# One buffer of gathered rows for all tiles in place of two, ids loaded tile by tile, and two hardware loops

**Profiler page.** How to read it: one execution, slowest core, us unless ns; L and a number is a source line. 1 busy time by engine, 2 the same in 40 slices (tenths; PEclk the granted TensorE clock), 3 DMA queues, 4 the chain that set the end, 5 groups by cost and what they waited for, 6 DMA issues and landing times.

```text
span 137.8 us, 2247 instructions
## 1 busy us (share of the span) xinstructions
PE 108.2 (78%) x736; PEld 97.0 (70%) x736; DVE 75.1 (55%) x232; ACT 79.5 (58%) x238; POOL 78.1 (57%) x84
## 2 busy tenths in 40 slices
PE   5807995967979498784999786999696998756991
PEld 5706783655756376684999685999595998656981
DVE  1266585856859300999323999233999035992000
ACT  3216226281855693999714999525999426992222
POOL 2388787887887787778777877787775000000000
PEclk9985699999999869999999999999999999997799
DMA  3964564556459983122212221223112000000000
GB/s 55 211 189 153 193 207 150 186 166 186 157 171 262 285 260 134 49 61 58 56 39 73 62 61 39 57 57 82 44 52 57 5 1 20 0 0 0 5 0 1
DMA packets 7275, 13.23 MB, mean 96 GB/s; under 512 B 2319, under 2 KB 3383, under 8 KB 7266
## 3 DMA queue, kind: packets, MB, share of 16 engines
q1 hardware_dynamic: 4690, 7.86, 18.2%
q0 software_dynamic: 2432, 4.99, 13.4%
q10 hardware_dynamic: 144, 0.26, 1.1%
HBM read 13.10 MB, written 0.00 MB: 95 GB/s over the span
## 4 chain that ended last, share of the span: by engine, by line
PE 55%; DVE 25%; issue 9%; DMA 7%; ACT 1%; DVEq 0%; SPq 0%
PE gram L393 23%; DVE zt L182 20%; PE gram L428 17%; DMA tbl<-picked_tables 7%; PE ps L437 6%; PE gram L419 5%; DVE zt L174 4%; PE tp L406 3%; ACT part L254 0%; ACT h L320 0%; PE ps L446 0%; ACT xt L254 0%; SPq L207 0%; DVEq L72 0%; DVEq L374 0%
## 5 line engine op out<-in xcount | busy, mean ns | idle before, releaser
L246 POOL DMA_INDIRECT rows<-tbl,idx x76 | 77.2, 1016 | 26.6 <-issue 22.9
L254 ACT ACTIVATE zt<-gram 26x48 f32<-26x48 f32 (+1 forms) x160 | 37.2, 233 | 7.4 <-PE gram L419 5.3
L393 PE MATMUL gram<-hot,part 125*128 125x512 f32 x112 | 31.9, 443 | 11.8 <-issue 6.9
L393 PEld LDWEIGHTS gram<-hot,part 125*128 125x128 f32 x112 | 23.2, 214 | 19.6 <-issue 8.1
L419 PE MATMUL gram<-xt 128*125 128x104 f32 x256 | 30.4, 274 | 6.3 <-DVE zt L182 4.3
L419 PEld LDWEIGHTS gram<-xt 128*125 128x125 f32 x256 | 28.8, 189 | 7.9 <-ACT zt L254 6.8
L182 DVE COPY zt<-gram 26x48 f32<-26x48 f32 x128 | 31.1, 243 | 2.0
L428 PE MATMUL gram<-zt,w_sb 128*128 128x128 f32 x192 | 25.3, 289 | 7.0 <-DVE zt L182 7.0
L428 PEld LDWEIGHTS gram<-zt,w_sb 128*128 128x128 f32 x192 | 24.0, 204 | 7.7 <-issue 7.7
L347 DVE TENSOR_SCALAR hot<-ids_all,row_no 125x512 fp32r<-125x512 int32 x49 | 20.1, 481 | 4.8 <-DMA ids_all<-picked_ids 4.8
L254 ACT ACTIVATE part<-tbl 125x512 fp32r<-125x512 f32 x14 | 8.0, 622 | 21.2 <-DMA tbl<-picked_tables 21.2
(11 more groups left out here) (19 smaller groups left out, 26.4 us busy)
## 6 DMA issues: line engine op xcount, KB each, us to landing
tbl<-picked_tables SPq DMA_DIRECT2D x7, 500.0 KB
ids_all<-picked_ids SPq DMA_DIRECT2D x6, 256.0 KB, 19.8
w_sb<-w SPq DMA_DIRECT2D x6, 256.0 KB, 5.9
rows<-tbl,idx POOLq DMA_INDIRECT x76, 2.8
w_sb<-w SPq DMA_DIRECT2D x1, 512.0 KB, 11.7
ids_all<-picked_ids ACTq DMA_DIRECT2D x1, 256.0 KB, 5.2
found<-x_t SPq DMA_DIRECT2D x1, 256.0 KB, 22.7
zt<-x_t SPq DMA_DIRECT2D x12, 18.0 KB
```

The costliest lines, as they stand in the source:

```text
L246: pool.indirect_dma_start(rows[:, t % 2, p - AHEAD, :], None, tables[f][:, :], bass.IndirectOffsetOnAxis(ap=idx[:, t, f:f + 1], axis=0),). ...
L254: return act.activation(dst, src, ACT.Copy)
L393: last = pe.matmul(lookup_bank(k), part[0:SP_ROWS, i, n, c, :], hot[0:SP_ROWS, i, c, :], start=n == 0 and c == 0, stop=n == PARTS - 1 and ...
```

**Old kernel.**

| | before |
|---|---|
| time, median of 3 runs | 139.6 us |
| time of the profiled execution | 139.6 us |
| its span | 137.8 us |
| mean granted TensorE clock | 0.95 |
| PE busy (TensorE matmuls) | 108.2 us, 78% |
| ACT busy (ScalarE) | 79.5 us, 58% |
| POOL busy (GpSimd) | 78.1 us, 57% |
| DVE busy (VectorE) | 75.1 us, 55% |
| bytes moved by DMA | 13.23 MB |

**Computes.**

```python
# 26 tables of 1,000 to 125,000 rows x 128; ids (512, 26); r_dense_x (512, 128)
e = jnp.stack([tbl_0[ids[:, 0]], ..., tbl_25[ids[:, 25]]], axis=1)      # 512 x 26 x 128
combined = jnp.concatenate([e, r_dense_x[:, None, :]], axis=1)          # 512 x 27 x 128
interact = jnp.einsum('bfd,bgd->bfg', combined, combined)
z = interact[:, _TRIU_I, _TRIU_J]                                       # 351 pairs a sample
h = jnp.concatenate([z, r_dense_x], axis=1)                             # 479
h = jnp.maximum(h @ W_top1 + b_top1, 0.0)                               # 512
h = jnp.maximum(h @ W_top2 + b_top2, 0.0)                               # 256
y = h @ W_top3
```

**Modification.**

`rows` has one half in place of two, so gathers of a tile's block wait for the transposes of that block in the tile before; TensorE adds one to the five transpose semaphores at its start, so that the waits of tile 0 pass. `idx` holds the ids of two tiles. They are loaded tile by tile: tile 0's at the head of SyncE's queue, tile 1's behind the seven picked tables, tiles 2's and 3's once all gathers of two tiles before have landed. GpSimd's gathers run in a hardware loop of two iterations of two tiles, and TensorE's first three tiles in a hardware loop of three iterations, with waits against registers.

```diff
-        idx = sb("idx", [P, TILES, FIELDS], I32)
-        rows = sb("rows", [P, 2, VECS - AHEAD, D])
+        idx = sb("idx", [P, 2, FIELDS], I32)
+        rows = sb("rows", [P, VECS - AHEAD, D])
...
-            eng.wait_ge(s_tr[k], t + 1)
+            eng.wait_ge(s_tr[k], t + 2)
...
         def _(sp):
-            sp.dma_start(idx[:, :, :], ids_v).then_inc(s_idx, 16)
+            def row_ids(t):
+                sp.dma_start(idx[:, t % 2, :], ids_v[:, t, :]).then_inc(s_idx[t % 2], 16)
+
+            row_ids(0)
             picked_table_loads(sp, 0)
             for k in range(1, K):
                 picked_id_loads(sp, k)
                 picked_table_loads(sp, k)
+            row_ids(1)
             sp.dma_start(found[:, 0, :], x_t[0:D].rearrange("d t b -> d (t b)")).then_inc(s_dense, 16)
...
             for t in range(1, TILES):
+                if t + 1 < TILES:
+
+                    for k in range(NB):
+                        sp.wait_ge(s_rows[k], gathers[k] * t)
+                    row_ids(t + 1)
...
-            pool.wait_ge(s_idx, 16)
-            for t in range(TILES):
-                for k, blk in enumerate(BLOCKS):
-                    if t >= 2:
-                        pool.wait_ge(s_tr[k], t - 1)
+            with pool.Fori(0, TILES // 2) as pair:
+                for i in range(2):
+                    t = 2 * pair + i
+                    pool.wait_ge(s_idx[i], 16 * pair + 16)
+                    for k, blk in enumerate(BLOCKS):
+                        pool.wait_ge(s_tr[k], t + 1)
                         pool.sem_inc(s_pool, 1)
-                    for p in blk:
-                        f = ORDER[p]
-                        pool.indirect_dma_start(
-                            rows[:, t % 2, p - AHEAD, :], None, tables[f][:, :],
-                            bass.IndirectOffsetOnAxis(ap=idx[:, t, f:f + 1], axis=0),
-                        ).then_inc(s_rows[t % 2][k], 16)
+                        for p in blk:
+                            f = ORDER[p]
+                            pool.indirect_dma_start(
+                                rows[:, p - AHEAD, :], None, tables[f][:, :],
+                                bass.IndirectOffsetOnAxis(ap=idx[:, i, f:f + 1], axis=0),
+                            ).then_inc(s_rows[k], 16)
...
         def _(pe):
+            for k in range(NB):
+                pe.sem_inc(s_tr[k], 1)
...
-                pe.wait_ge(s_rows[t % 2][k], gathers[k] * (t // 2 + 1))
+                pe.wait_ge(s_rows[k], gathers[k] * t + gathers[k])
...
-                    last = pe.transpose(tp[:, k % TP, i, :], rows[:, t % 2, p - AHEAD, :], ident[:, :])
+                    last = pe.transpose(tp[:, k % TP, i, :], rows[:, p - AHEAD, :], ident[:, :])
...
-            for t in range(TILES - 1):
+            with pe.Fori(0, TILES - 1) as t:
                 layers(t, (transposes(t + 1, k, True) for k in range(NB)))
```

More of the change, by code:

```diff
@@ L132, in build @@
         s_found = sem("found_copied")
-        s_idx = sem("idx_in")
+        s_idx = [sem(f"idx_in_{i}") for i in range(2)]
         s_dense = sem("dense_in")
         s_spare = sem("spare_rows_in")
-        s_rows = [[sem(f"rows_in_{i}_{k}") for k in range(NB)] for i in range(2)]
+        s_rows = [sem(f"rows_in_{k}") for k in range(NB)]
         s_w1 = sem("w1_in")
```

**Outcome.** New time over old: 1.0393, so slower.

The kernel after the change takes 145.67 us (median of 4 runs, 144.97 to 146.16), the kernel before 139.89 us beside it (137.93 to 140.36): a ratio of 1.0393, 95% interval [1.0274, 1.0514]. It is slower by about 5.8 us. The ratio is taken over the fast executions alone, among them some of 13 further ones of the kernel after, which took 143.17 to 147.28 us.

What follows compares the result with a forecast made beforehand. GpSimd's gathers, held by late ids, were to set the end: ids 44 + gathers 74 + landing 2.8 + tail 25.8 = 146.6 us of span, plus 1.8 us to time, 148.4 us; predicted 148.5 us, 142.5 to 153 us.

Steps and rivals of the forecast that it cites:

- Where the ids would land: Tile 1's ids, issued behind the seven tables, land at 42 to 48 us, while GpSimd would be ready at about 31 us.
- How long the gathers take from there: From the ids on, GpSimd issues 57 gathers without a pause, in 72 to 75 us.
- the time to landing: After GpSimd's 57 gathers, 2.8 us until the last rows have landed.
- The tail: From the last block's transposes to the end, 25.8 us as before.
- a lower clock: TensorE's longer idle times may lower its clock for a stretch; no size given.
- The path through the last block: The end follows from GpSimd's last gather: its landing, 2.8 us, then the last block's transposes to the end, 25.8 us.
- That one buffer of rows would cost some 4 us by itself: With early ids, tile 2's gathers still wait for tile 1's transposes, near 64 us, giving 142 us of span.
- That TensorE's loop might add some tenths of a microsecond a turn: TensorE's hardware loop may add some tenths of a microsecond a turn, mostly ahead of waits for VectorE.

**Why the prediction was right in direction and range, and which of its terms were off.**

**The main cause** is that the ids of tile 1 are issued behind the seven tables. They land at 43.9 us, GpSimd stands still for 12.2 us, and since its 19 gathers a tile need 23.7 us (1.25 us each) where the other engines need 20, it can't make up for it. Its last gather is issued 10.2 us later, and TensorE, which never waited for rows from 55 us on before, waits for them 9.8 us in all. Moving that one load to the head of the queue took the changed kernel from 145.67 to 138.92 us (ratio to the kernel before 0.9856); making only the ids late in the unchanged kernel gave 146.72 us (1.0421, against 1.0393 for the whole change).

**Where the ids would land** was predicted at 42 to 48 us, 44 in the sum, from the load of x_t at the same place of the queue (22.7 us to landing) and from the 19.8 us that other loads took. They landed at 43.9 us, and GpSimd went on at 44.8 us. Those two rows give 48.0 and 45.1 us, so that 44 was met to 0.1 us is luck; the range is not. What carried the step was to read a load's time to landing from its neighbours in the queue and not from its size. The Trainium skill, "DMA: Bandwidth & Descriptors", "Queues, rings and completion order", states that on each DMA engine a ring's descriptors are consumed in order; the trace agrees, with 18.7 us for 13 KB behind the tables and 3.8 us for the same size at the head of the queue.

**How long the gathers take from there** was the mis-sized term. It was put at 74 us for 57 gathers, from a mean of 1.32 us over the whole run before. Measured are 69.9 us from the first to the last issue (44.83 to 114.72 us, 56 steps of 1.25 us), 4.1 us less. The mean had mixed two levels: while the tables were loading about half of the gathers took 1.02 to 1.65 us, with 0.3 us between them, later all took 0.94 and 0.3 us. Everything that the delay pushes lies in the second stretch. And the time to landing, 2.8 us in the sum and 2.5 us measured, counts from the issue, so the last gather's own step did not belong in the sum beside it. With measured terms, 44.8 + 69.9 + 2.5 + 25.8 = 143.0 us of span; the four timed executions had 143.1 to 144.3 us, and 13 further ones 141.3 to 145.5 us. The predicted sum was 146.6 us of span, 148.5 us of time against 145.67 measured.

**The tail** of 25.8 us from the last transposes to the end was 28.0 us in the profiled execution, 118.35 to 146.4 us. Of the 2.2 us more, 1.2 us are the last layer 1 and the four matmuls behind it at the lower clock, and 0.9 us is the write of the result, which had landed unusually quickly in the profile before (1.5 us; all other kernels 2.1 to 2.5). The prediction had named a lower clock behind longer idle times as possible and put no price on it. The profile shows it at one wait of TensorE for rows (granted clock 0.56, 24 matmuls in 4.66 us in place of 2.92), and not at another as long. How much of the 5.8 us it makes up is not shown.

**The path through the last block** was not quite the one in the profiled execution. TensorE waited for the third block of the last tile, whose last gather comes seven gathers before the end and landed at 108.5 us. The last block's rows had landed at 114.7 + 2.5 = 117.2 us and were transposed at 118.35 us. Without the 1.74 us that the 24 matmuls between ran longer, TensorE would have come to the last block at 116.6 us, an estimate, and waited for it as predicted. The two blocks are that close.

**That one buffer of rows would cost some 4 us by itself**, with 142 us of span against 137.8 us, was wrong. The wait exists, 4.0 us long where one buffer alone was tried, but the kernel took 140.91 us, ratio 0.9956 [0.9884, 1.0028]. The sum let GpSimd go on at 64 us, with 38 steps of 1.3 us and 2.8 us for landing. It went on at 62.6 us, and with 37 steps of 1.25 us the last gather, issued at 108.8 us, lands 2.5 us later, at the moment its block is transposed, 111.3 us. The lead of the second buffer was larger than needed by just about what was taken.

**That TensorE's loop might add some tenths of a microsecond a turn, mostly ahead of waits for VectorE,** was somewhat too high in size. Where no rows are late, a tile took 0.12 to 0.17 us longer in a kernel with the loops than in one without (the two also load the ids differently), so the waits did not hide it. In the changed kernel it does not reach the time: with both loops written out it took 146.45 us, no less than with them.

The account as a whole: to have the last rows landed when the kernel before transposes them, at 111.9 us, GpSimd had to go on by 111.9 - 2.5 - 56 x 1.25 = 39.4 us. In the changed kernel it went on at 44.8 us, 5.4 us past it, and the loss is 5.8 us. Of its stand of 12.2 us the rest was hidden by the lead. With the load one place earlier, behind six tables, GpSimd went on at 40.1 us and the loss was 2.1 us (1.0213 [1.007, 1.0356]), of which this sum explains 0.7 us. The 24 matmuls behind a wait for rows took 1.1 us longer there, at the lower clock, but the profiled execution of that kernel was too short to show a loss of 2.1 us, so its split stays open. And the lead that hides a part of the stand is the lead over the kernel before: beside the changed kernel with the ids at the head, which took 138.92 us and whose last rows land 0.3 us before they are transposed, nothing of a late last gather is hidden.

**What to carry to other kernels.**

A small load that gates an engine which issues everything else belongs at the head of its queue: its time to landing is that of what stands ahead of it, here 18.7 us for 13 KB. An engine that is busy for only 57% of the span, as GpSimd was before, or counts as off the critical path may still have no slack, if its period a tile (23.7 us) is longer than the pace of the kernel (20 us) and only its head start hides that; compare periods and leads, not busy shares. And when such a chain is delayed, price its steps at the rate of the stretch they are moved into (1.25 us here), not at the mean of the run (1.32 us).

**What the runs showed of the hardware that was not expected.**

- The period of GpSimd's 128-row indirect DMAs was 1.25 us without exception from about 50 us on, in the kernels before and after, but durations alone of 1.02 to 1.65 us, for about half of them, while 500 KB tables were loading: 4 gathers from 29.69 to 35.60 us took 1.53, 1.28, 0.94 and 0.94 us, the kernel before.
- The first products could start at 50.27 us after and 52.77 us before. GpSimd's pause left the DMA engines at 136 GB/s from 33 to 43.9 us, against 187 GB/s before, so less traffic ran beside the tables. That pause is not the whole reason: with the ids at the head of the queue, and so without it, the first products began at 51.01 us. In the changed kernel it brought nothing, as the gathers set the end.
- The clock of the last layer 1 fell in the kernel before too, behind a wait of 2.6 us for VectorE: 4.54 us for 24 matmuls that took 2.92 us in the three tiles ahead of it.
